# Six attention layers: who waits for the shifted values, and when the layer weights are issued

**Profile.** The page is one execution under the profiler, slowest core; times in us unless marked ns, Lnnn a source line. Parts: engine busy times, 40 slices in busy tenths (PEclk is TensorE's granted clock), DMA queues, the critical chain, the costliest instruction groups (busy, mean ns, idle before and its releaser), DMA issues. The chain is left out here.

```text
span 2310.3 us, 80732 instructions
## 1 busy us (share of the span) xinstructions
PE 1985.4 (86%) x33532; PEld 1478.6 (64%) x33532; DVE 1755.7 (76%) x3964; ACT 1459.2 (63%) x5172; POOL 1242.0 (54%) x869
## 2 busy tenths in 40 slices
PE   5549999999999999999999999999999946672477
PEld 2228867687675877768778687776878723341355
DVE  4569978698786987869878698786978757676744
ACT  2229868588685977858778587785868715350122
POOL 1128857488673886838767487674866611121000
PEclk8679999999999999999999999999999977785699
DMA  2001111121111211102111021110201100001000
GB/s 100 0 31 43 38 36 52 28 69 38 36 52 28 70 37 42 52 26 69 34 44 54 24 71 31 46 52 25 68 27 34 36 12 1 1 0 56 0 0 18
DMA packets 88156, 85.56 MB, mean 37 GB/s; under 512 B 15360, under 2 KB 82944, under 8 KB 87168
## 3 DMA queue, kind: packets, MB, share of 16 engines
q1 hardware_dynamic: 87808, 80.62, 12.3%
HBM read 25.51 MB, written 1.05 MB: 11 GB/s over the span
## 5 line engine op out<-in xcount | busy, mean ns | idle before, releaser
L996 POOL TENSOR_TENSOR RN<-N,minus_half 128x8 f32<-128x8 f32 x384 | 632.7, 1648 | 174.1 <-DVE N L924 174.1
L835 ACT ACTIVATE PB<-PS,NMX 128x64 f32<-128x64 f32 x1536 | 469.1, 332 | 30.1 <-DVE NMX L944 29.8
L595 PE MATMUL PS<-WQ,XS 128*128 128x256 f32 x1536 | 438.3, 408 | 14.7 <-SPq L540 13.0
L835 ACT ACTIVATION_READ_ACCUMULATOR PB<-PS,NMX 128x1 f32 x1536 | 341.2, 222 | 0.0
L991 POOL TENSOR_TENSOR RR<-R1B,R2B 128x512 f32<-128x512 f32 x192 | 244.7, 1275 | 107.9 <-DVE QK L954 107.9
L991 POOL TENSOR_TENSOR RR<-R 128x512 f32<-128x512 f32 x192 | 244.6, 1274 | 100.9 <-DVE QK L954 100.9
L595 PEld LDWEIGHTS PS<-WQ,XS 128*128 128x128 f32 x1536 | 263.2, 191 | 52.4 <-SPq L540 13.3
L818 ACT ACTIVATE QKT<-PS 128x512 f32<-128x512 f32 x384 | 229.2, 597 | 91.1 <-PE PS L681 90.9
L954 DVE SCALAR_TENSOR_TENSOR QK<-RN,RR 128x512 f32<-128x512 f32 x384 | 261.7, 682 | 0.6 <-POOL RR L991 0.6
L826 ACT ACTIVATE XB<-PS 128x512 f32<-128x512 f32 (+1 forms) x386 | 231.6, 600 | 45.8 <-PE PS L701 45.3
L924 DVE TENSOR_REDUCE N<-SQ 128x8 f32<-128x512 f32 x384 | 259.6, 676 | 0.0
(11 more groups left out here) (212 smaller groups left out, 3686.6 us busy)
## 6 DMA issues: line engine op xcount, KB each, us to landing
VS<-XB SPq DMA_DIRECT2D x384, 96.0 KB
VS<-XB SPq DMA_DIRECT2D x288, 32.0 KB
WQ<-in_wqkv SPq DMA_DIRECT2D x40, 192.0 KB, 2.4
WO<-in_wo SPq DMA_DIRECT2D x6, 512.0 KB, 4.1
XS<-XT SPq DMA_DIRECT2D x10, 256.0 KB, 3.1
XS<-XT SPq DMA_DIRECT2D x10, 255.8 KB, 3.9
BIG<-in_wgu SPq DMA_DIRECT2D x1, 2048.0 KB, 8.5
W<-in_w SPq DMA_DIRECT2D x6, 341.0 KB, 4.2
```

Of the source, the lines that this page charges most:

```text
L595: mm = nc.tensor.matmul(PQ[:, m % 2, j * 256:(j + 1) * 256], XSb[b][:, t0:t0 + P], WQ[:, pair * 384:pair * 384 + 256], start=True, stop=True)
L835: ex = nc.scalar.activation(PB[:, g % 2, u, :], SC[:, h, DH * t:DH * t + DH], ACT.Exp, bias=NMX[:, u:u + 1], accum_out=PSUMS[:, g % 2, u:u ...
L996: nc.gpsimd.tensor_tensor(RN[:, g % 2, :], N2[:, g % 2, :], minus_half[:, :], ALU.pow)
```

**Starting point.**

| | before |
|---|---|
| time, median of 3 (lowest to highest) | 2313.72 us (2307.11 to 2321.18) |
| profiled execution: time, span | 2312.12 us, 2310.3 us |
| TensorE matmul busy (PE) | 1985.4 us, 86% |
| VectorE (DVE), ScalarE (ACT), GpSimd (POOL) busy | 1755.7 us, 1459.2 us, 1242.0 us |
| shifted values: 384 transfers of 96 KB, 288 of 32 KB | in the DMA part of the page |

**Reference program.**

```python
for i in range(DEPTH):                       # 6 layers
    x = attn_layer(shift_tokens(x), Wqkv[i], q_scale[i], k_scale[i], Wo[i]) + x
    x = ffn_layer(shift_tokens(x), ln_g[i], ln_b[i], W1[i], b1[i], W2[i], b2[i]) + x

def local_attention(q, k, v):                # 16 heads of 64, windows of 32
    ...
    bk2, bv2 = (look(bk), look(bv))          # keys and values of a window and of the one before
    sim = jnp.einsum('bhwie,bhwje->bhwij', bq, bk2) * QK_SCALE
    sim = jnp.where(mask, -jnp.finfo(sim.dtype).max, sim)
    attn = jax.nn.softmax(sim, -1)
    out = jnp.einsum('bhwij,bhwje->bhwie', attn, bv2)
```

**Modification.** The sync engine no longer waits for the shifted values; each of the four chunks has a semaphore of its own, which the two transfers raise by 32 and on which TensorE waits itself. The four other weights of a layer are issued one at a time, two steps apart and from step 7 of the next layer on, in place of together at step 5, and their landing is collected at step 18 instead of 12. The landing of a pair's qkv weights is collected two steps later than before.

```diff
--- before.py
+++ after.py
@@ -439,8 +439,7 @@
             pn_in = flow("probabilities_normalised")
             vp_ps = flow("values_and_transposed_probabilities_in_psum")
             vp_in = flow("values_and_transposed_probabilities_copied")
-            vs_dma = flow("shifted_values_dma")
-            vs_in = flow("shifted_values_ready")
+            vs_dma = [flow("shifted_values_dma_%d" % k) for k in range(CH)]
             o_ps = flow("attention_out_in_psum")
             o_free = flow("attention_out_copied")
             x_in = flow("attention_residual_added")
@@ -520,10 +519,11 @@
             with nc.Block() as block:
                 @block.sync
                 def _(sp):
-                    def load_layer(l):
-                        for dst, name in ((PL[:, :], "pl"), (WO[:, :, :], "wo"), (W1[:, :], "w1"),
-                                          (W2[:, :, :], "w2")):
-                            sp.dma_start(dst, a[name][l]).then_inc(layer_dma.sem, 16)
+                    layer_weights = ((PL, "pl"), (W1, "w1"), (W2, "w2"), (WO, "wo"))
+
+                    def load_weights(l, k):
+                        dst, name = layer_weights[k]
+                        sp.dma_start(dst[...], a[name][l]).then_inc(layer_dma.sem, 16)
 
                     def load_scales(l):
                         src = a["qks"][l:l + 1, :, :].partition_broadcast(P)
@@ -534,35 +534,35 @@
                         sp.dma_start(XSb[b][0:D // 2, :], XT[0:D // 2, b, :]).then_inc(xs_dma.sem, 16)
                         sp.dma_start(XSb[b][D // 2:P, 1:S], XT[D // 2:P, b, 0:S - 1]).then_inc(xs_dma.sem, 16)
 
-                    load_layer(0)
+                    for k in range(4):
+                        load_weights(0, k)
                     if LAYERS > 1:
                         load_scales(1)
                     sp.sem_inc(wq_in.sem, PAIRS)
                     for g in range(-1, TOTAL + 3):
                         l, b, pair, c = where(g + 1)
-                        loading = there(g) and where(g)[1] == B - 1 and g % CH == CH - 1 and where(g)[0] + 1 < LAYERS
-                        if loading:
+                        loaded = there(g - 2) and where(g - 2)[1] == B - 1 and (g - 2) % CH == CH - 1 and \
+                            where(g - 2)[0] + 1 < LAYERS
+                        if loaded:
                             sp.wait_ge(wq_dma.sem, wq_dma.take(16))
                             sp.sem_inc(wq_in.sem, 1)
                         if there(g + 1):
                             sp.wait_ge(vp_in.sem, g + 2)
-                            sp.dma_start(VS[WIN:P, c, :, :], VX[0:P - WIN, c, :, :]).then_inc(vs_dma.sem, 16)
+                            sp.dma_start(VS[WIN:P, c, :, :], VX[0:P - WIN, c, :, :]).then_inc(vs_dma[c].sem, 16)
                             if c == 0:
                                 sp.dma_start(VS[0:WIN, 0, 1, :], VX[P - WIN:P, 0, 0, :])\
-                                    .then_inc(vs_dma.sem, 16)
+                                    .then_inc(vs_dma[c].sem, 16)
                             else:
                                 o = (c - 1) * 512 + P
                                 last = XBf[P - WIN:P, o:o + 768].rearrange("p (j n) -> p j n", j=2)
-                                sp.dma_start(VS[0:WIN, c, :, :], last[:, :, 0:P]).then_inc(vs_dma.sem, 16)
-                            sp.wait_ge(vs_dma.sem, vs_dma.take(32))
-                            sp.sem_inc(vs_in.sem, 1)
+                                sp.dma_start(VS[0:WIN, c, :, :], last[:, :, 0:P]).then_inc(vs_dma[c].sem, 16)
                             if b == B - 1 and c == CH - 1 and l + 1 < LAYERS:
                                 cols = slice(pair * 384, (pair + 1) * 384)
                                 sp.dma_start(WQ[:, cols], a["wqkv"][l + 1, :, cols]).then_inc(wq_dma.sem, 16)
                         if g % (B * SLOT) == 6 and 1 <= g // (B * SLOT) < LAYERS - 1:
                             sp.wait_ge(qks_free.sem, qks_free.take())
                             load_scales(g // (B * SLOT) + 1)
-                        if g % (B * SLOT) == 12:
+                        if g % (B * SLOT) == 18:
                             sp.wait_ge(layer_dma.sem, layer_dma.take(4 * 16))
                             for f in (layer_pe, layer_act, layer_dve):
                                 sp.sem_inc(f.sem, 1)
@@ -573,9 +573,11 @@
                         if done and done[0] + 1 < LAYERS:
                             sp.wait_ge(xo_in.sem, NH * (g // SLOT))
                             shift_out(done[1])
-                            if done[1] == B - 1:
-                                load_layer(done[0] + 1)
-                    for f in (wq_dma, vs_dma, qks_free, layer_dma, qks_dma):
+                        for k in range(4):
+                            done = feed_forward_at(g - 5 - 2 * k)
+                            if done and done[1] == B - 1 and done[0] + 1 < LAYERS:
+                                load_weights(done[0] + 1, k)
+                    for f in (wq_dma, qks_free, layer_dma, qks_dma):
                         f.settle(sp)
 
                 @block.tensor
@@ -686,7 +688,8 @@
                         if there(g - 1) or there(g - 3):
                             pe.wait_ge(vp_in.sem, vp_in.take())
                         if there(g - 3):
-                            pe.wait_ge(vs_in.sem, vs_in.take())
+                            vs_in = vs_dma[(g - 3) % CH]
+                            pe.wait_ge(vs_in.sem, vs_in.take(32))
                         if probs:
                             pe.wait_ge(pn_in.sem, pn_in.take())
                             for h in range(2):
@@ -748,7 +751,7 @@
                             feed_forward(*ffn, g)
 
                     def settle():
-                        for f in (qk_in, vs_in, pn_in, sc_free, qkt_in, xs_dma, wq_in, vp_in, o_free,
+                        for f in (*vs_dma, qk_in, pn_in, sc_free, qkt_in, xs_dma, wq_in, vp_in, o_free,
                                   layer_pe, shift_in, ntok_in, xn_in, gelu_free, xo_in):
                             f.settle(pe)
                     for g in range(-3, TOTAL + 4):
```

**Effect.** Change in run time: -2.7%.

| | before | after |
|---|---|---|
| time, median | 2316.37 us | 2252.82 us |
| lowest to highest of 4 runs | 2307.11 to 2321.18 us | 2250.74 to 2254.90 us |
| profiled execution: time, span | 2312.12 us, 2310.3 us | 2254.90 us, 2253.1 us |
| PE busy | 1985.4 us | 1972.8 us |

The kernel before had one more run beside the changed one, which moves its median from 2313.72 to 2316.37 us. The kernel became 2.7% faster: the ratio of the times is 0.9728, with an interval of 0.9706 to 0.975. The runs also lie closer together, within 4.2 us where those of before spread over 14.1 us. The clock has no part in the difference: the granted clock of the layer stage is 0.99 in both profiled executions (140 to 1850 us before, 140 to 1790 us after), near the upper of TensorE's two levels, 2.4 GHz.

The account below looks back on a forecast made before the run. The prediction took TensorE to be close to the bound in the layer stage, as the engine that fills the steps. It summed 2313.7 - 46.1 (wait removed) + 2 (new waits) = 2269.6 us, range 2258 to 2284.

Parts of the forecast that it names:

- Its one sizeable wait stands before the transposes; the queue's sleep explains it.: Layer stage: TensorE's wait before the transposes of the probabilities, 46.1 us in 49 places, comes from the SP queue's sleeps.
- The change removes the sleep, so the wait should go.: Shifted transfers are issued once their values are copied, at least two steps early; the 46.1 us before the transposes goes.
- the idle recorded for that wait, 46.1: TensorE's idle before the transposes of the probabilities, 46.1 us, subtracted whole since almost all of it lies on the path.
- 2 us for new waits: Allowance added to the forecast for new waits on other engines after the change: 2 us.
- A delay is not made up: Sync engine's queue in the layer stage: one turn is nearly as long as TensorE's step of 3.26 us, so delays remain.
- stalls that come from the transfers themselves stay, 2338 us: Opposing case: stalls stay and 20 weight issues each add one like 1.23 us, 25 us in all; slower had chance 0.03.
- the two steps of 3.26 us: Lead of a step's shifted transfer before TensorE needs it: at least two steps, against a longest wait of 4.3 us.

**Why the prediction had the way right and the size too small.**

The main cause: before, the sync engine's queue slept in each turn until the shifted values that it had just issued had landed, and in each fourth turn of some batches also until a block of qkv weights had. Four turns with the second sleep then took 14.75 us in the mean of 25 such periods, where TensorE's four steps take 13.04. The queue used up its lead, and TensorE stood still before the transposes of the probabilities: 56.6 us in the profiled execution, against 0.7 us after the change, with spans 57.2 us apart. Of the 56.6 us, 39.3 lie in the batches that load qkv weights; 17.1 lie behind the feed-forward, where the queue issued a layer's other weights in one go and then slept up to 4.3 us on the values issued behind them. With TensorE's own wait alone, the weights left as they were, the kernel took 2255.78 us against 2310.83 us, a ratio of 0.9757 (0.972 to 0.9794), about that of the whole change, 0.9728 (0.9706 to 0.975).

- **"Its one sizeable wait stands before the transposes; the queue's sleep explains it."** Right, and shown: in each of four variants and in the change, the time without that wait comes to between 2251 and 2257 us. Most of the loss takes both sleeps together. With the sleep on the values left and the landing of the qkv weights collected later, the 39.3 us lost in the batches that load them fell to 4.2; with the sleep on the qkv weights left and that on the values gone, the whole loss fell to 1.1 us.
- **"The change removes the sleep, so the wait should go."** Right. It is not that TensorE waits on the transfers itself: with the queue still handing the values on, but a turn later, the kernel took 2255.54 us. It is that a turn no longer holds a whole transfer from issue to landing. The Trainium skill, "DMA: Bandwidth & Descriptors", "Rules for kernel authors", advises to issue a transfer early and to wait on its semaphore late; the trace agrees, with 15.7 us of sleep on the values in that kernel where there were 614.8.
- **The sum, the median of before, 2313.7, less the idle recorded for that wait, 46.1, plus 2 for new waits.** This is the step that failed; the term was mis-sized. The 46.1 us is the idle that the rows record, counted from the end of the record of the matmul before. In an undisturbed step the next start lies 0.16 us inside that record (0.44 us after a start whose record is 0.60 us long), so each recorded wait is short by that much: 49 of them sum to 54.4 us from start to start, 8.3 more than recorded. Another 15 steps slipped by 2.3 us together with no idle in the rows, which makes the 56.6 us. So 10.5 of the 16.8 us by which the forecast missed lie in this term.
- **The rest of the gap, 6.3 us.** The allowance of 2 us for new waits is part of it, 0.6 us is what the spans differ by beyond the 56.6 us, and 3.7 us come from taking one profiled execution for the median run: that of before, 2312.12 us, lies 1.6 us below the median of three that the sum started from, and that of after, 2254.90 us, 2.1 us above its median. The kernel with the wait varies from run to run (2303.94 to 2321.18 us), the changed one hardly does (2250.74 to 2254.90 us). That the landing of the transfers varies is the likely reason, but no trace shows it, since only one execution of each kernel was profiled.
- **"2 us for new waits on other engines."** There was one new pause of 1.3 us on TensorE in the layer stage, in the attention output, and none of the size that the forecast had to fear.
- **"A delay is not made up", since a turn is nearly as long as a step.** Half right. A turn without a second sleep, in which the queue did not wait for the values to be copied, took 3.11 us in the mean of 104 turns of those batches before, against the step of 3.26 us, but from 2.5 to 4.8 us each, and the short ones do make up a delay: with the weights issued and collected later, 11 of 25 periods took less than TensorE's four steps. What could not be made up was a second sleep in every fourth turn. With the landing of the qkv weights collected two turns later and nothing else changed the kernel took 2276.35 us, and with all of the weights' part alone 2271.08 us: each part of the change shortens the turn. Against 2310.83 us the weights' part alone brought 39.8 us and TensorE's own wait alone 55.1 us, so the two do not add; the second covers what the first brings.
- **The other side, "stalls that come from the transfers themselves stay, 2338 us".** It did not come: the transfers take 2.1 us in the median and at most 4.4 us to land in the changed kernel, against the two steps of 3.26 us that the prediction gave them, and TensorE did not wait for them.

**What to carry to other kernels.**

A queue that issues transfers and sleeps on each of them is an engine with a step time of its own: add up its turn over a full period, issue, landing and every other wait in it, and compare it with the step of the engine that it feeds. To shorten it, collect each landing a turn or more after its issue; who then does the waiting mattered little here. For what a wait on TensorE costs, measure from start to start against an undisturbed step, and where the runs spread widely, do not take one profile's loss for the loss of the median run.

**What the runs showed that was not expected.**

The recorded idle before a matmul was too short by 0.16 to 0.17 us per wait, and what is missing there stands as busy time: the page's sum for PE is 12.6 us larger in the kernel that waits. The Trainium skill, "Perfetto Trace Analysis", "Tensor Engine Instruction (MATMUL, LD_WEIGHTS)", says that the profiler estimates the end of a matmul from the size of the instruction and a delay of the SBUF, and does not observe it. No run here shows how an end is found; what the traces show, 1985.4 us of busy time in one kernel and 1972.8 us in the other for the same count of matmuls, fits it.

A transfer of qkv weights ahead of the shifted values in the same queue delayed them less than the queue's sleep on it cost. In the 40 turns behind such an issue, the mean sleep on the shifted values was 1.95 us with the weights in flight (the kernel with the weights issued and collected later) and 1.49 us where the queue had slept until they landed (the kernel before). That is 0.46 us more, against a sleep on the weights of 2.3 us each (90.9 us over 40).
